# Graph attention and expert routing on one core: the norm moved ahead of a gather, and the count products in rounded numbers

## The chip, the cores and the metric

The kernel runs on one core of one Trainium2 chip. The metric is the time of one execution on the device in microseconds. Before the change it is 2438.89 us, the median of three runs (2437.89 to 2439.96).

## The reference

The input is x (10000 rows of 1024 numbers) with 10000 edges (src, dst). Cut to what is computed:

```
xn = layernorm(x);  h = xn @ W
e  = exp(-leaky_relu(al[src] + ar[dst]))
x  = x + elu(segment_sum(e * h[dst], src) / (segment_sum(e, src) + 1e-5))
y  = layernorm(x)
scores = softmax(y @ gate_w + gate_b);  weights, indices = top_k(scores, 2)     # 8 experts
routed = sum over the 2 chosen experts of weights * swiglu_expert(y)
x + mean over 2 shared experts of swiglu_shared(y) + routed
```

The numbers are float32 throughout.

## The kernel before

The work has three stages, one after the other. In the **edge stage** (up to about 1100 us) 79 tiles of 128 edges are gathered, weighted, multiplied by W and added into a table `acc` in device memory. In the **routing stage** (to about 1760 us) 79 tiles of 128 rows of x each get their row of `acc`, are normalised, go through the two shared experts, and are put into lists by the pair of experts that they chose. In the **expert stage** tiles of the lists are gathered, run through their two experts, and added to the output. The change touches the routing stage alone.

Every engine has its own instruction list. The order is written out by hand in the function `route_step(j, c)` that each engine has; step c works on several tiles at once, each at another point of its way. The middle of the stage is a loop of 16 turns (`ROUTE_LOOP`) of four steps; a few steps before and after it are written out. Engines wait for each other through counting semaphores. An instruction that waits holds back everything behind it on its engine, and so do DMAs on the queue of the engine that issues them.

The way of one tile t through step numbers:

- SyncE loads its 128 row numbers into `where_t` (`load_where`, L457, six steps ahead) and the tile of x (L454, five ahead). It also stores the output tile (L466), the normalised rows (`normed<-xn`) and, once a group, the chosen weights (`store_chosen`, L490), for which it waits until GpSimd has put them in order.
- GpSimd gathers the rows of `acc` by `where_t` into `acc_t` (`gather_acc`, L673, five steps ahead). It waits for x1 of the tile before last (`x1_ready`) and for `where_t`.
- VectorE works out the divisor (`weight`, L1264 to L1270), for which the gather must have landed; ScalarE takes exp (L955) and relu (L959) of the gathered rows; VectorE puts x1 together in L1280 and L1285 and writes minus the mean in L1289, which signals `x1_ready`.
- ScalarE squares x1 (L964, with the sum), GpSimd works out the norm from the sum in three small instructions (`power_of`, L715, L718, L720), ScalarE normalises (`normalize`, L974).
- TensorE transposes the rows (L1658), multiplies by the shared experts' weights and the gate (L1672, L1674), transposes the gated unit (L1681), and makes the output product `dp` (L1692). VectorE adds it to x1 (`shared_out`, L1312, the tile z) and forms the gated unit (L1296, L1299).

In a step, ScalarE's order is: copies of the transposes (L994, L981), square (L964), gates and tanh, exp (L955), normalise (L974), relu (L959). VectorE's is: z (L1312), gated unit, x1 (L1280, L1285, L1289), low half of the transposed unit (L1305), divisor (L1264), and then one part for a group of four tiles: `pick` in the steps with c mod 4 = 2 (the largest gates), `classify` with 3 (a row of 64 classes per token, one of them 1, into `in_class`, L1349), `weigh` with 0, `put_in_list` with 1.

Once in four steps TensorE runs `place_rows(g)` ahead of the output product: the place of each token in the list of its class is the number of tokens of that class before it. Three kinds of product add up in one bank: `earlier_rows` times all four `in_class` tiles (L1642, 256 columns), `all_ones` times one earlier tile for the later ones (L1646, 192, 128 and 64 columns), and `all_ones` times the running count (L1649). GpSimd adds the four tiles to the running count (`count`, L697, L704) and scatters the token numbers into the lists (`write_list`, L743).

GpSimd's order within a step is:

```
if is_tile(j, c + 5, TL) and (not isinstance(j, int) or c >= -3):
    gather_acc(j, c + 5)
if is_tile(j, c + 3, TL):
    power_of(j, c + 3)
```

and then the fourth scatter of a group or `count`, the other scatters, and `order_weights` (L683 to L691).

Of the kernel before, what the change touches and what calls it, by code (L numbers as in the profile page):

```python
# [97 lines left out]
def build(nc, x, idx, keys, where0, w, a, up, gate_b, b1, b2, dn, ob, out):  # L98
# [19 lines left out]
    with whole:  # L118
# [67 lines left out]
        with tables:  # L186

            first = tile(tables, "first", [P, NE, D], f32r)
            with route:
# [34 lines left out]
                probs = tile(route, "probs", [P, 2, GROUP])  # L224
                swap = tile(route, "swap", [P, 3, GROUP])
                pair = tile(route, "pair", [P, 3, GROUP])
                in_class = tile(route, "in_class", [P, GROUP, NC])
                placed = tile(route, "placed", [P, GROUP, NC])
                place_f = tile(route, "place_f", [P, GROUP])
                place_idx = tile(route, "place_idx", [P, GROUP], i32)  # L230
# [20 lines left out]
                row_no = tile(route, "row_no", [P, 1])  # L251
                new_row = tile(route, "new_row", [P, 1])
                beyond = tile(route, "beyond", [P, 1])
                earlier_rows = tile(route, "earlier_rows", [P, P])
                earlier_classes = tile(route, "earlier_classes", [P, 2, NC])
                all_ones = tile(route, "all_ones", [P, P])
                counted = tile(route, "counted", [P, P])

            with expert:
# [300 lines left out]
        def _(pool):  # L560
# [133 lines left out]
            def count(g):  # L694
                pool.wait_ge(S["placed_done"], g + 1)
                if in_group(g) == GROUP:
                    order.done(pool.tensor_tensor(out=two_classes[:, :, :], in0=in_class[:, 0:2, :],  # L697
                                                  in1=in_class[:, 2:4, :], op=ALU.add))
                    order.wait()
                    parts = [two_classes[:, i, :] for i in range(2)]  # L700
                else:
                    parts = [in_class[:, i, :] for i in range(in_group(g))]
                for i, part in enumerate(parts):
                    last = pool.tensor_tensor(out=counted[:, 0:NC], in0=counted[:, 0:NC], in1=part, op=ALU.add)  # L704
                    if i < len(parts) - 1:
                        order.done(last)
                        order.wait()
                last.then_inc(S["counted_ready"], 1)
# [37 lines left out]
                    ).then_inc(S["list_written"], 16)  # L746

            def route_step(j, c):
                if is_tile(j, c + 5, TL) and (not isinstance(j, int) or c >= -3):
                    gather_acc(j, c + 5)  # L750
                if is_tile(j, c + 3, TL):
                    power_of(j, c + 3)
                if is_group(j, c, 8) and not at_end(j + (c - 8) // GROUP):
                    write_list(j + (c - 8) // GROUP, 3)
                if is_group(j, c, 4):
                    g = j + (c - 4) // GROUP
                    count(g)
                    if at_end(g):
                        if not is_last(g):
                            order_weights(g)  # L760
                        for i in range(in_group(g)):
                            write_list(g, i)
                        if is_last(g):
                            order_weights(g)
                for i in range(GROUP - 1):
                    if is_group(j, c, 5 + i) and not at_end(j + (c - 5 - i) // GROUP):
                        write_list(j + (c - 5 - i) // GROUP, i)
                if is_group(j, c, 5) and not at_end(j + (c - 5) // GROUP):
                    order_weights(j + (c - 5) // GROUP)

            def constants():

                pool.iota(tok_ids[:, :], pattern=[[P, TL]], base=0, channel_multiplier=1)
                for out_, pattern in ((class_no, [[1, NC]]), (class_row, [[CAP, NC]]),
# [4 lines left out]
                          allow_small_or_imprecise_dtypes=True)  # L779
                pool.iota(row_no[:, :], pattern=[[1, 1]], base=0, channel_multiplier=1,  # L780
                          allow_small_or_imprecise_dtypes=True)
                for t in (earlier_rows[:, :], earlier_classes[:, 0, :], earlier_classes[:, 1, :], all_ones[:, :],
                          new_row[:, :]):
                    pool.memset(t, 1.0)
                pool.memset(beyond[:, :], 0.0)
# [2 lines left out]
                pool.iota(tok_ids[:, TL - 1:TL], pattern=[[1, 1]], base=N - P, channel_multiplier=1)  # L788
                pool.iota(counted[0:1, 0:NC], pattern=[[CAP * P, NC]], base=0, channel_multiplier=0,
                          allow_small_or_imprecise_dtypes=True)  # L790
                pool.affine_select(out=earlier_rows[:, :], in_=earlier_rows[:, :], compare_op=ALU.is_gt, fill=0.0,
                                   base=0, pattern=[[1, P]], channel_multiplier=-1)
                for i, base in ((0, 0), (1, 1)):
                    pool.affine_select(out=earlier_classes[:, i, :], in_=earlier_classes[:, i, :],
# [331 lines left out]
        def _(dve):  # L1126
# [204 lines left out]
            def classify(g):  # L1331

                n = in_group(g)
                wait(dve, S["chosen_stored"], g * 16)
                dve.wait_ge(S["picked"], g + 1)
                order.done(dve.tensor_copy(chosen[:, 0:n, 2:4], top_at[:, 0:n, 0:2]))
                order.wait()
                dve.tensor_tensor(out=swap[:, 0, 0:n], in0=chosen[:, 0:n, 2], in1=chosen[:, 0:n, 3], op=ALU.is_lt)
                dve.tensor_tensor(out=pair[:, 0, 0:n], in0=chosen[:, 0:n, 2], in1=chosen[:, 0:n, 3], op=ALU.min)
                order.done(dve.tensor_tensor(out=pair[:, 1, 0:n], in0=chosen[:, 0:n, 2], in1=chosen[:, 0:n, 3],  # L1340
                                             op=ALU.add))
                order.wait()
                order.done(dve.scalar_tensor_tensor(out=pair[:, 2, 0:n], in0=pair[:, 0, 0:n], scalar=NE - 1.0,
                                                    in1=pair[:, 1, 0:n], op0=ALU.mult, op1=ALU.add))
                order.wait()
                wait(dve, S["counted_ready"], g)
                if isinstance(g, int) and g == 0:
                    dve.wait_ge(S["const_ready"], 4)
                of_class = dve.tensor_tensor(out=in_class[:, 0:n, :],  # L1349
                                             in0=class_no[:, :].unsqueeze(1).to_broadcast([P, n, NC]),  # L1350
                                             in1=pair[:, 2, 0:n].unsqueeze(2).to_broadcast([P, n, NC]),
                                             op=ALU.is_equal)
                if n < GROUP:
                    order.done(of_class)
                    order.wait()
                    of_class = dve.tensor_scalar(out=in_class[:, n - 1, :], in0=in_class[:, n - 1, :],
                                                 scalar1=new_row[:, :], scalar2=None, op0=ALU.mult)
                of_class.then_inc(S["class_ready"], 1)

# [15 lines left out]
            def put_in_list(g):  # L1375

                n = in_group(g)
                dve.wait_ge(S["placed_done"], g + 1)
                order.done(dve.tensor_tensor(out=placed[:, 0:n, :], in0=in_class[:, 0:n, :],
                                             in1=tg[:, 0:n * NC].rearrange("p (i c) -> p i c", i=n), op=ALU.mult))  # L1380
                order.wait()
                dve.sem_inc(S["placed_seen"], 1)
# [204 lines left out]
        def _(pe):  # L1587
# [46 lines left out]
            def place_rows(g):  # L1634
# [9 lines left out]
                for i in range(n - 1):  # L1644
# [1 line left out]
                    pe.matmul(tg[:, (i + 1) * NC:n * NC], all_ones[:, :],  # L1646
                              in_class[:, i, :].unsqueeze(1).to_broadcast([P, later, NC]),
                              start=False, stop=False, skip_group_check=True)
                last = pe.matmul(tg[:, 0:n * NC], all_ones[:, :],  # L1649
                                 counted[:, 0:NC].unsqueeze(1).to_broadcast([P, n, NC]), start=False, stop=True)  # L1650
                last.then_inc(S["placed_done"], 1)

# [42 lines left out]
            def count_tiles():  # L1695

                pe.wait_ge(S["counted_ready"], GROUPS)
                pe.wait_ge(S["gate_ready"], TL)
                pe.matmul(pu[:, 1, 0:P], counted[:, :], all_ones[:, :], start=True, stop=True
                          ).then_inc(S["counts_done"], 1)  # L1700
                pe.wait_ge(S["tiles_ready"], 1)
                pe.matmul(pu[:, 1, P:2 * P], tiles_of[:, :].to_broadcast([P, P]),
# [150 lines left out]
```

## Time and profile before

| | before |
|---|---|
| median of the runs | 2438.89 us |
| profiled execution, whole | 2440.23 us |
| its span, first to last instruction | 2438.1 us |
| granted clock of TensorE, mean | 0.984 |
| TensorE busy | 2266.4 us (93%) |
| VectorE busy | 1730.1 us (71%) |
| GpSimd busy | 1443.3 us (59%) |
| ScalarE busy | 1289.2 us (53%) |

The span is the time from the first to the last instruction of the profiled execution; the execution as a whole is 2.1 us longer. Busy time counts an engine's computing instructions; matmuls overlap, so a busy TensorE is not one at its peak. In the rows, L-numbers are lines of the kernel, an arrow points from what is read to what is written, and the text behind "idle before" in brackets says how long the engine stood before that instruction and what ended the wait.

### The profile page before, as it was taken

Reading aid. Unit: us, or ns where it says so; the run is one execution under the profiler, and the core shown is the slowest. Engines: PE = TensorE matmul, PEld = TensorE weight load, DVE = VectorE, ACT = ScalarE, POOL = GpSimd, SP = SyncE. Lnnn points to the kernel's source line nnn. Section 1 sums busy time; section 2 is a strip of 40 time slices with the busy share of each in tenths; the row PEclk is TensorE's granted clock in tenths of the full one; section 3 lists DMA queues with packets and bytes.
Section 4 is the critical chain, followed back from the end, with each engine's and each line's share of the span. In section 5 each row is a group of like instructions: output and inputs, shape, how many; then the busy total and the mean of one; then the engine's idle time right before and its main releaser. Section 6 shows DMA issues by size and latency. Waiting matters only on the chain.

```text
span 2438.1 us, 44971 instructions
## 1 busy us (share of the span) xinstructions
PE 2266.4 (93%) x11705; PEld 1882.9 (77%) x11706; DVE 1730.1 (71%) x4881; ACT 1289.2 (53%) x1898; POOL 1443.3 (59%) x1508
## 2 busy tenths in 40 slices
PE   3999999999999999995999999998789999999997
PEld 2888888888888888884777777776668788878886
DVE  8667666676666666634777777776668888888886
ACT  3233233232232222326777777776467777777775
POOL 5555555555545555533555565555468777777775
PEclk9999999999999999997999999999889999999999
DMA  5444444545555565546778788878634677777540
GB/s 196 132 146 126 155 149 135 161 137 159 162 148 167 154 165 167 152 111 220 235 238 252 252 251 251 244 242 281 188 83 93 142 169 165 160 173 166 116 88 6
DMA packets 191571, 410.60 MB, mean 168 GB/s; under 512 B 74906, under 2 KB 94814, under 8 KB 191466
## 3 DMA queue, kind: packets, MB, share of 16 engines
q0 software_dynamic: 83248, 206.89, 34.8%
q1 hardware_dynamic: 107226, 199.08, 25.7%
q10 hardware_dynamic: 1056, 4.19, 0.7%
q14 instruction: 29, 0.24, 0.0%
q8 instruction: 12, 0.20, 0.0%
HBM read 254.05 MB, written 228.91 MB: 198 GB/s over the span
## 4 chain that ended last, share of the span: by engine, by line
PE 59%; DMA 11%; issue 11%; DVE 7%; POOL 6%; ACT 2%; SPq 1%; POOLq 1%; DVEq 1%; ACTq 0%
PE hp L1594 36%; DMA rows_t<-normed,tok_T 6%; PE agg L1612 6%; PE pu L1755 4%; DMA where_t<-where 4%; PE tp L1744 2%; PE pu L1756 2%; DVE glu_e L1555 2%; PE dp L1692 2%; PE pu L1672 2%; POOL acc_t L673 1%; POOL listed L743 1%; DVE x L1280 1%; DVE sum_t L1511 1%; POOL of_row L718 1%
## 5 line engine op out<-in xcount | busy, mean ns | idle before, releaser
L1594 PE MATMUL hp<-w_hi,aggT_hi 128*128 128x512 f32 x1264 | 402.9, 400 | 0.0
L1594 PE MATMUL hp<-w_hi,aggT_lo 128*128 128x512 f32 x1264 | 397.0, 395 | 0.0
L1594 PE MATMUL hp<-w_lo,aggT_hi 128*128 128x512 f32 x1264 | 396.9, 395 | 0.0
L1672 PE MATMUL pu<-up_sh,xnT 128*128 128x264 f32 x1264 | 311.5, 390 | 1.1 <-ACT xnT L981 1.1
L1594 PEld LDWEIGHTS hp<-w_hi,aggT_lo 128*128 128x128 f32 x1264 | 236.9, 187 | 58.0
L1594 PEld LDWEIGHTS hp<-w_lo,aggT_hi 128*128 128x128 f32 x1264 | 236.9, 187 | 57.2
L1594 PEld LDWEIGHTS hp<-w_hi,aggT_hi 128*128 128x128 f32 x1264 | 231.4, 188 | 50.8
L1672 PEld LDWEIGHTS pu<-up_sh,xnT 128*128 128x128 f32 x1264 | 236.2, 192 | 40.4 <-ACT xnT L981 1.5
L856 POOL DMA_INDIRECT out<-sum_t,tok_T x105 | 167.3, 1593 | 114.5 <-DVE sum_t L1511 93.6
L906 ACT ACTIVATE x_e<-dst_rows,affine 128x1024 f32<-128x1024 f32 x79 | 98.4, 1245 | 244.5 <-DVE affine L1208 244.5
L576 POOL DMA_INDIRECT src_rows<-in_x,edge_idx x79 | 98.2, 1243 | 197.9 <-DMA src_keys<-in_keys 184.6
L603 POOL DMA_INDIRECT where<-edge_no_two,first_idx_two x79 | 81.9, 1037 | 214.0 <-DVE first_idx_two L1202 206.7
L673 POOL DMA_INDIRECT acc_t<-acc,where_t x79 | 82.7, 1047 | 193.7 <-DVE of_row L1289 103.2
L918 ACT ACTIVATE result<-hp 128x1024 f32<-128x1024 f32 x79 | 80.9, 1025 | 194.7 <-PE hp L1594 194.7
L1612 PEld LDWEIGHTS agg<-same,x_e 128*128 128x128 f32 x1264 | 156.0, 195 | 26.1 <-ACT x_e L906 10.9
L1511 DVE SCALAR_TENSOR_TENSOR sum_t<-tg,w_two,sum_t 128x1024 f32<-128x1024 f32 x104 | 133.3, 1282 | 58.8 <-ACT sum_t L1079 58.3
L1612 PE MATMUL agg<-same,x_e 128*128 128x128 f32 x1264 | 157.0, 278 | 18.7 <-ACT x_e L906 18.7
L1194 DVE TENSOR_SCALAR of_edge<-where_e_two 128x1 f32<-128x1 int32 x79 | 12.1, 154 | 207.0 <-DMA where_e_two<-where,edge_idx 207.0
L1755 PE MATMUL pu<-up_hl,x_hi 128*128 128x512 f32 x424 | 157.8, 410 | 0.1
L1755 PE MATMUL pu<-pair_up,x_hi 128*128 128x512 f32 x416 | 151.0, 401 | 0.3 <-issue 0.3
L616 POOL DMA_INDIRECT acc<-result,add_idx_two x79 | 128.2, 1622 | 35.1 <-ACT add_idx_two L920 20.1
L904 ACT ACTIVATE of_edge<-of_edge 128x1 f32<-128x1 f32 x79 | 16.0, 203 | 244.7 <-DVE of_edge L1189 244.7
(242 smaller groups left out, 5892.6 us busy)
## 6 DMA issues: line engine op xcount, KB each, us to landing
acc<-result SPq DMA_DIRECT2D x79, 520.0 KB, 4.9
x_in<-in_x SPq DMA_DIRECT2D x79, 512.0 KB, 4.0
normed<-xn SPq DMA_DIRECT2D x78, 512.0 KB, 4.6
out<-z_t SPq DMA_DIRECT2D x78, 512.0 KB
up_raw<-in_up SPq DMA_DIRECT2D x18, 287.0 KB, 5.2
src_keys<-in_keys SPq DMA_DIRECT2D x79, 64.0 KB, 2.9
w_raw<-in_w SPq DMA_DIRECT2D x8, 512.0 KB, 9.0
first<-down_d SPq DMA_DIRECT2D x1, 4096.0 KB, 17.5
```

The costliest lines, as they stand in the source:

```text
L576: pool.indirect_dma_start(out=rows[:, s, :], out_offset=None, in_=x, in_offset=bass.IndirectOffsetOnAxis(ap=edge_idx[s][:, col:col + 1], a ...
L603: pool.indirect_dma_start(out=where, out_offset=bass.IndirectOffsetOnAxis(ap=first_idx[s][:, :], axis=0), in_=edge_no[s][:, :], in_offset= ...
L616: pool.indirect_dma_start(out=acc, out_offset=bass.IndirectOffsetOnAxis(ap=add_idx[s][0:n, :], axis=0), in_=result[0:n, s, :], in_offset=N ...
L673: pool.indirect_dma_start(out=acc_t[:, c % 2, :], out_offset=None, in_=acc, in_offset=bass.IndirectOffsetOnAxis(ap=where_t[c % 4][:, :], a ...
L856: pool.indirect_dma_start(out=out, out_offset=bass.IndirectOffsetOnAxis(ap=tok_T[:, t:t + 1], axis=0), in_=sum_t[:, u, :], in_offset=None, ...
L906: act.activation(x_e[:, s, :], dst_rows[:, s, :], ACT.Identity, scale=affine[:, 0:1], bias=affine[:, 1:2]).then_inc(S["xe_ready"], 1)
L918: act.activation(result[:, s, 0:D], hp[s][:, :], ACT.Copy).then_inc(S["hp_free"], 1)
L1511: dve.scalar_tensor_tensor(out=sum_t[:, u, :], in0=outputs_of(j, c)[1], scalar=w_two[:, c % 4, 1:2], in1=sum_t[:, u, :], op0=ALU.mult, op1 ...
L1594: mm = pe.matmul(out_ap[:, c0:c1], left, right[:, c0:c1], start=s, stop=e)
L1612: pe.matmul(agg[:, d * P:(d + 1) * P], x_e[:, s, d * P:(d + 1) * P], same[:, s, :], start=True, stop=True)
L1672: pe.matmul(to, xnT[:, u, d, :], up_sh[:, d, :], start=d == 0, stop=False)
L1755: pe.matmul(pu[:, 0, :], x_hi[:, u, d, :], own, start=d == 0, stop=False, skip_group_check=True)
```

## The change

GpSimd's two calls in `route_step` change places. `in_class`, `earlier_rows` and `all_ones` become tiles of the rounded type f32r, in which a product is made in one instruction; readers that need plain float32 read the same bits as f32. L1642 and L1646 thereby take two rounded operands, while L1649 and the two products at the end of the stage stay plain. The values are 0 and 1, which the rounded type holds exactly.

```diff
@@ tiles
-                in_class = tile(route, "in_class", [P, GROUP, NC])
+                in_class = tile(route, "in_class", [P, GROUP, NC], f32r)
-                earlier_rows = tile(route, "earlier_rows", [P, P])
+                earlier_rows = tile(route, "earlier_rows", [P, P], f32r)
-                all_ones = tile(route, "all_ones", [P, P])
+                all_ones = tile(route, "all_ones", [P, P], f32r)
@@ GpSimd, count(g)
-                    order.done(pool.tensor_tensor(out=two_classes[:, :, :], in0=in_class[:, 0:2, :],
-                                                  in1=in_class[:, 2:4, :], op=ALU.add))
+                    order.done(pool.tensor_tensor(out=two_classes[:, :, :], in0=in_class[:, 0:2, :].bitcast(f32),
+                                                  in1=in_class[:, 2:4, :].bitcast(f32), op=ALU.add))
@@ GpSimd, route_step(j, c)
+                if is_tile(j, c + 3, TL):
+                    power_of(j, c + 3)
                 if is_tile(j, c + 5, TL) and (not isinstance(j, int) or c >= -3):
                     gather_acc(j, c + 5)
-                if is_tile(j, c + 3, TL):
-                    power_of(j, c + 3)
@@ VectorE, put_in_list(g)
-                order.done(dve.tensor_tensor(out=placed[:, 0:n, :], in0=in_class[:, 0:n, :],
+                order.done(dve.tensor_tensor(out=placed[:, 0:n, :], in0=in_class[:, 0:n, :].bitcast(f32),
@@ TensorE, place_rows(g)
-                last = pe.matmul(tg[:, 0:n * NC], all_ones[:, :],
+                last = pe.matmul(tg[:, 0:n * NC], all_ones[:, :].bitcast(f32),
                                  counted[:, 0:NC].unsqueeze(1).to_broadcast([P, n, NC]), start=False, stop=True)
...
```

## Rows read from the trace of the kernel before

**Rows 1.** Busy time by stretch, the routing loop: busy and instruction count per engine, clock, DMA share, GB/s.
```profile
1165.00:1640.00 475.00, 444.48 (x2223) 360.21 (x2221) 359.63 (x1121) 366.90 (x564) 279.02 (x438) 1.00 0.81 244
```
**Rows 2.** Waits, then one group by line, of the same stretch (us, times, longest).
```profile
ACT xn L974 <- POOL of_row L720: 61.3, 60, 2.8
...
DVE x L1285 <- ACT acc_t L959: 32.0, 38, 2.6
...
L1264 DVE TENSOR_SCALAR den<-acc_t 128x1 f32<-128x1 f32 x61 | 9.0, 147 | 10.8 <-DMA acc_t<-acc,where_t 10.5
```
**Rows 3.** Timeline of VectorE (start us, us, engine, line, operation).
```profile
1129.79 0.15 DVE L1289 TENSOR_SCALAR of_row<-x_sum 128x1 f32<-128x1 f32 x1
...
1417.52 0.15 DVE L1289 TENSOR_SCALAR of_row<-x_sum 128x1 f32<-128x1 f32 x1
...
1421.28 1.22 DVE L1312 SCALAR_TENSOR_TENSOR z_t<-dp,x 128x1024 f32<-128x1024 f32 x1 [1.35 <-PE dp L1692]
...
1425.93 0.15 DVE L1289 TENSOR_SCALAR of_row<-x_sum 128x1 f32<-128x1 f32 x1
...
1428.86 1.23 DVE L1312 SCALAR_TENSOR_TENSOR z_t<-dp,x 128x1024 f32<-128x1024 f32 x1
...
1433.30 0.15 DVE L1289 TENSOR_SCALAR of_row<-x_sum 128x1 f32<-128x1 f32 x1
...
1440.61 0.15 DVE L1289 TENSOR_SCALAR of_row<-x_sum 128x1 f32<-128x1 f32 x1
...
1443.18 1.23 DVE L1312 SCALAR_TENSOR_TENSOR z_t<-dp,x 128x1024 f32<-128x1024 f32 x1 [0.49 <-PE dp L1692]
```
**Rows 4.** Timeline of ScalarE, the pick pass.
```profile
1434.55 0.19 ACT L964 ACTIVATION_READ_ACCUMULATOR exp_y<-x,of_row 128x1 f32 x1
```
**Rows 5.** Timeline of GpSimd, the pick pass and the next gather.
```profile
1434.60 1.05 POOL L673 DMA_INDIRECT acc_t<-acc,where_t  x1 [0.71 <-issue]
1435.73 0.19 POOL L715 TENSOR_SCALAR of_row<-of_row 128x1 f32<-128x1 f32 x1
...
1436.65 0.19 POOL L720 TENSOR_TENSOR of_row<-of_row 128x1 f32<-128x1 f32 x1
1437.49 1.11 POOL L743 DMA_INDIRECT listed<-tok,place_idx  x1 [0.64 <-issue]
1442.23 1.03 POOL L673 DMA_INDIRECT acc_t<-acc,where_t  x1 [3.64 <-ACT exp_y L964]
```
**Rows 6.** Timeline of TensorE, `place_rows` and the output product behind it.
```profile
1417.48 0.59 PE L1642 MATMUL tg<-in_class,earlier_rows 128*128 128x256 f32 x2
1417.91 0.88 PE L1646 MATMUL tg<-in_class,all_ones 128*128 128x192 f32 x6
1418.63 0.65 PE L1649 MATMUL tg<-counted,all_ones 128*128 128x256 f32 x2
1418.93 0.81 PE L1692 MATMUL dp<-shared_hi,gT_hi 128*128 128x512 f32 x2
```
**Rows 7.** Timeline of TensorE in the expert stage, rounded products.
```profile
2002.66 0.28 PE L1756 MATMUL pu<-up_hl,x_lo 128*128 128x256 f32 x1
2002.78 0.39 PE L1755 MATMUL pu<-up_hl,x_hi 128*128 128x512 f32 x1
```
**Rows 8.** Timeline of GpSimd in the first steps of the stage.
```profile
1132.93 0.86 POOL L720 TENSOR_TENSOR of_row<-of_row 128x1 f32<-128x1 f32 x1
```
**Rows 9.** Landing of the gather L673: list pass, pick pass, all 79.
```profile
DMA to landing us min/median/max: 4.8/4.8/4.8
...
DMA to landing us min/median/max: 6.3/6.3/6.3
...
DMA to landing us min/median/max: 4.1/5.9/7.9
```
**Rows 10.** Busy time by stretch around SyncE's wait, columns as in rows 1.
```profile
1430.67:1434.67 4.00, 3.66 (x21) 3.03 (x21) 3.11 (x8) 3.44 (x7) 3.02 (x7) 1.00 0.06 21
1434.67:1448.67 14.00, 13.32 (x68) 10.74 (x67) 11.42 (x39) 11.04 (x19) 6.97 (x10) 1.00 0.97 318
```

More of the change, by code:

```diff
@@ L701, in count @@
                 else:
-                    parts = [in_class[:, i, :] for i in range(in_group(g))]
+                    parts = [in_class[:, i, :].bitcast(f32) for i in range(in_group(g))]
                 for i, part in enumerate(parts):
@@ L781, in constants @@
                           allow_small_or_imprecise_dtypes=True)
-                for t in (earlier_rows[:, :], earlier_classes[:, 0, :], earlier_classes[:, 1, :], all_ones[:, :],
+                for t in (earlier_rows[:, :].bitcast(f32), earlier_classes[:, 0, :], earlier_classes[:, 1, :], all_ones[:, :].bitcast(f32),
                           new_row[:, :]):
@@ L790, in constants @@
                           allow_small_or_imprecise_dtypes=True)
-                pool.affine_select(out=earlier_rows[:, :], in_=earlier_rows[:, :], compare_op=ALU.is_gt, fill=0.0,
+                pool.affine_select(out=earlier_rows[:, :], in_=earlier_rows[:, :].bitcast(f32), compare_op=ALU.is_gt, fill=0.0,
                                    base=0, pattern=[[1, P]], channel_multiplier=-1)
@@ L1355, in classify @@
                     order.wait()
-                    of_class = dve.tensor_scalar(out=in_class[:, n - 1, :], in0=in_class[:, n - 1, :],
+                    of_class = dve.tensor_scalar(out=in_class[:, n - 1, :], in0=in_class[:, n - 1, :].bitcast(f32),
                                                  scalar1=new_row[:, :], scalar2=None, op0=ALU.mult)
@@ L1698, in count_tiles @@
                 pe.wait_ge(S["gate_ready"], TL)
-                pe.matmul(pu[:, 1, 0:P], counted[:, :], all_ones[:, :], start=True, stop=True
+                pe.matmul(pu[:, 1, 0:P], counted[:, :], all_ones[:, :].bitcast(f32), start=True, stop=True
                           ).then_inc(S["counts_done"], 1)
```

## Prediction

> **What bounds the kernel now.** I read the busy times by stretch first. The routing loop (1165 to 1640 us of the span) keeps TensorE busy for 444.48 of 475 us and the DMA engines for 0.81 of it, at the full clock (1.00, the 2.4 GHz level) [rows 1]. No engine of the other three comes near. Then the waits: inside that loop ScalarE stands before the normalisation (L974) for 61.3 us until GpSimd's norm (L720) is there, and VectorE before L1285 for 32.0 us until ScalarE's relu (L959) [rows 2]. So there is a ring besides TensorE. I then followed it in the timelines, from one end of L1289 ("x ready") to the next. x is ready at 1433.45 (row start plus 0.15) [rows 3]. ScalarE squares until 1434.74 [rows 4], but GpSimd started the gather at 1434.60 and is in it for 1.05 us, so its three norm instructions run only from 1435.73 to 1436.84 [rows 5]. Then L974, L959, L1285 and L1289, and x is ready again at 1440.76 [rows 3]: 7.31 us.
>
> Four such passes make a group, named here by what VectorE does for the group after x: weigh (x at 1417.67; TensorE has `place_rows` in it), list (1426.08), pick (1433.45), classify (1440.76). The first three take 8.41, 7.37 and 7.31 us [rows 3]. The stretch of 475 us holds 61 tiles (the count in the L1264 row, [rows 2]), so a group is 31.15 us on average and the classify pass the rest, about 8.1.
>
> **TensorE's part: the count products.** In `place_rows` the stream of L1642, L1646 and L1649 runs from 1417.48 to 1418.93, 1.45 us: L1642 is 0.43, L1646 0.72, L1649 0.30 until the next product [rows 6]. L1649 stays plain f32. L1642 is 256 columns wide, and a rounded product of 256 columns takes 0.12 us from start to start [rows 7]: saves 0.31. Rounded products narrower than 256 columns (L1646: 192, 128, 64) are in no row. Bounds: they run at the pace of now (saves nothing) or each in no more than the 0.12 of the 256 wide one (0.72 to 0.36, saves 0.36); a gain beyond that, to column count alone, would be 0.72 to 0.18. I take the middle, about 0.2, because the weight load of each stays and the rows say nothing nearer. Total 0.5 a group, ends 0.3 and 0.85. It lies on the path in the weigh pass, since L1692 (dp) follows directly [rows 6]: z starts 3.61 us after x there (1421.28) and x comes 4.6 us behind z (next part), so the pass is 8.2 as a rule (this one has 0.2 more) and falls to 7.7.
> The Trainium skill (TensorE: Matmul & The Clock Gate, section Back-to-back issue gap) puts a product with its weight load at about 81 ns for 128 columns. By that estimate L1646 would be 0.24 us and the whole saving 0.8; no row of this trace shows it.
>
> VectorE writing in_class in the rounded type and GpSimd reading it costs nothing that I can name: the instructions stay as many and as wide, bounds -0.1 and +0.1 a group, value 0.
>
> **The norm ahead of the gather: what it gives.** The square ends at x+1.29 [rows 3, 4]. Norm from x+1.4 (0.1 for the signal) for 1.11 us, done at x+2.5, where it is x+3.39 in the pick pass now. In the classify pass the gather waits on top for its `where_t` rows (the gather at 1442.23, x+1.5, [rows 5]), so more is given there. The ring without that wait is 7.31-0.88 = 6.45 us, below TensorE and VectorE. What is late next is VectorE: from the start of L1312 (z) at 1428.86 to x ready at 1433.45 are 4.6 us [rows 3], and z starts at about x+2.45, behind the output product (1443.18 less 1440.76 is 2.42, [rows 3]). A plain pass is then 7.05, the pick pass 7.17 (its MAX8 part needs the gates), the list pass stays 7.37 because its list work delays z by itself.
> In the start of the stage, where no group work runs, the norm ends at 1133.79 [rows 8], x+3.85 (x at 1129.94, [rows 3]), which with the ring's rest (7.31-3.39 = 3.92) makes passes of 7.8; at x+2.5 three of them come down to about 7.0: some 2.7 us once.
>
> **What it costs: the gather is issued later.** Now it starts at x+0.9 to x+1.6, beside the square. Afterwards it is queued behind the norm: x+2.5 and 0.65 us of issue ahead of a GpSimd DMA (0.64 in the row of L743, [rows 5]), so x+3.15, about 2.1 us later. Behind it on GpSimd stand the list scatter, the count and the weights' order; they have room (VectorE's L1285 holds the weights' order back in any case). Who waits for its landing is VectorE's L1264, right after the next x, and everything behind that in VectorE's order: group work, z, gated unit, next x. It needs the data at next x+0.12. Landings: 4.8 us from the issue in the list pass, 6.3 in the pick pass, and 4.1/5.9/7.9 (least, median, most) over all 79 [rows 9]. Today it lands mostly in time: 10.5 us of waiting at L1264 in the whole loop [rows 2].
> Is the landing shorter when it starts later? The DMA engines are full (share 0.97 over 14 us) except for one hole of 4 us per group (0.06) [rows 10], in which SyncE stands before the store of the chosen weights. The Trainium skill (DMA: Bandwidth & Descriptors, section Queues, rings and completion order) says that each DMA engine takes turns between the queues that have work. The trace agrees: the gather of the list pass, with one load beside it, lands in 4.8 us, that of the pick pass, issued into SyncE's burst, in 6.3 [rows 9]. So I take 6.2 for the pick pass (the burst lasts), 6.2 for the classify pass, 5.3 for the weigh pass (the load is nearly through by then), 4.5 for the list pass.
>
> With W the wait for the landing (landing minus last pass minus 0.12), the classify pass is W+6.55 (z at 1443.18 waited 0.49 for the product, so VectorE's den and classify work ended at x+1.93, [rows 3]; 4.6 from z), the weigh pass W+5.75 or 7.7, the list pass 7.37+W, the pick pass 7.17 or W+6.4.
> Pick: 7.17. Classify: W = 3.15+6.2-0.12-7.17 = 2.06, pass 8.6. Weigh: W = 0.6, hidden behind the count products, 7.7. List: W = 3.15+5.3-0.12-7.7 = 0.6, pass 8.0. Pick: W below 0. Sum 31.45, against 31.15 to 31.2 now: +0.25 a group. A gain in the count products is eaten by the W of the list pass next to it. Sixteen groups: +4; the start -2.7; the last `place_rows` -0.5. Net +1 us.
> The profiled execution took 2440.23 us with a span of 2438.1 (2.1 outside it); the median of the runs is 2438.89, 1.3 lower. I put the +1 on the median: 2440.
>
> **Rivals.**
> (A) *The ring's gain wins: faster.* A gather issued later meets an emptier queue; the classify gather has the load behind it, the next stores are only starting. For: 4.1 as the lowest and 4.8 with one load. Against: the share of 0.97 over 14 us [rows 10]. With 5.2 for pick, 5.0 elsewhere: W = 1.06, 0.43, 0.33: 7.6+7.7+7.7+7.17 = 30.2, -1.0 a group, 16 groups and the start -19: 2420. With 4.5 everywhere 29.3: about -33, 2406.
> (B) *The late gather becomes the bound: slower.* One mechanism: the gather issued in the pick pass lands after the next x and holds VectorE before the classify work, and the next one before the list work. It decides from landings of about 6.2 us on. If they are at the median 5.9 in the weigh pass and 0.7 and 0.8 above it in the pick and classify passes, which meet the burst: W = 2.46 gives 9.0; 7.7; W = 1.2 gives 8.6; 7.17: 32.45, +1.25 a group, +20-3: 2456. At the upper end, 7.3 for pick and no gain on the narrow products, 33.3: 2470.
> (C) *It does nothing:* another wait, the `where_t` rows or SyncE's hole, fixes the group at 31.1 whatever GpSimd's order. For: the hole stays and everything in a group is tied to it. Then only L1642 and the start count: 2436.
>
> **Chances.** No change with the trade even: 0.38, its own range 2430 to 2450 (0.22 within 0.2% of 2438.9, that is 2434 to 2444, about what a measurement can tell; 0.07 below, 0.09 above). (A) 0.31. (B) 0.27. (C) 0.04, within. Faster 0.07+0.30 = 0.37, within 0.27 (0.01 of A with it), slower 0.36. The range takes in A down to 2410 and B up to 2464.
>
> **What would show it.** Right: L974's wait on L720 falls by more than half; L1285's wait on L959 in plain passes is gone; L715 starts at x+1.4 and L673 at x+3.1; L1264's wait on the gather grows from 10.5 us in the loop to some 40; L1642 takes half as long or less per product. The widths of L1646 tell whether narrow rounded products gain. Wrong: if L1264's wait stays under 15 us, landings got shorter and (A) holds; if it passes 60, (B). If x to x is 31.1 per group with hardly any wait at L1264, (C).

## The result, and the profile after

The changed kernel takes 2482.68 us in the median (2472.41 to 2489.91, 4 runs) against 2439.43 us of the kernel before beside it: a ratio of 1.0175, interval 1.0157 to 1.0192, 43 us slower. Its profiled execution has a span of 2481.6 us.

The stretch of the routing loop, with the columns of [rows 1], and then the waits that answer to [rows 2], both of the changed kernel:

```profile
1165.00:1640.00 475.00, 412.10 (x2007) 335.29 (x2007) 337.17 (x1050) 343.01 (x524) 249.69 (x405) 0.97 0.75 228
```
```profile
DVE den L1264 <- DMA acc_t<-acc,where_t: 66.2, 31, 4.6
...
PE tg L1681 <- DVE glu_t L1299: 49.0, 24, 3.8
...
ACT xn L974 <- POOL of_row L720: 4.5, 10, 1.1
DVE x L1285 <- ACT acc_t L959: 1.6, 5, 0.7
```

The two waits that the change was to remove are gone: 4.5 us where 61.3 were, 1.6 where 32.0 were [rows 2]. But VectorE now stands 66.2 us for the landing of the gather (10.5 before), and TensorE 49.0 for the gated unit behind it. In 475 us TensorE issues 2007 products, 2223 before [rows 1]. Some 60 of the 216 fewer are no loss, since a rounded product is one instruction and a plain one two, four fewer in each group; the rest is work that was not reached. The DMA engines are less busy (0.75 against 0.81).

One pair of passes shows the chain. It is one of the longest: the second of them, a classify pass, takes 11.17 us, where the mean is 9.86 and the shortest 8.74. The timelines of the changed kernel, VectorE first:

```profile
1350.72 0.15 DVE L1289 TENSOR_SCALAR of_row<-x_sum 128x1 f32<-128x1 f32 x1
...
1357.78 0.15 DVE L1289 TENSOR_SCALAR of_row<-x_sum 128x1 f32<-128x1 f32 x1
...
1362.64 0.15 DVE L1264 TENSOR_SCALAR den<-acc_t 128x1 f32<-128x1 f32 x1 [4.51 <-DMA acc_t<-acc,where_t]
...
1368.95 0.15 DVE L1289 TENSOR_SCALAR of_row<-x_sum 128x1 f32<-128x1 f32 x1
```

then GpSimd:

```profile
1353.83 0.18 POOL L720 TENSOR_TENSOR of_row<-of_row 128x1 f32<-128x1 f32 x1
1354.68 1.15 POOL L673 DMA_INDIRECT acc_t<-acc,where_t  x1 [0.67 <-issue]
```

and TensorE:

```profile
1366.38 0.47 PE L1681 MATMUL tg<-ident,glu_t 128*128 128x128 f32 x1 [3.85 <-DVE glu_t L1299]
1366.65 1.91 PE L1658 MATMUL tp<-ident,xn 128*128 128x128 f32 x8
1368.35 2.03 PE L1672 MATMUL pu<-up_sh,xnT 128*128 128x264 f32 x6
...
1370.34 0.28 PE L1642 MATMUL tg<-in_class,earlier_rows 128*128 128x256 f32 x1
1370.46 0.42 PE L1646 MATMUL tg<-in_class,all_ones 128*128 128x192 f32 x3
1370.71 0.68 PE L1649 MATMUL tg<-counted,all_ones 128*128 128x256 f32 x2
1371.04 0.82 PE L1692 MATMUL dp<-shared_hi,gT_hi 128*128 128x512 f32 x2
```

x is ready at 1350.87. GpSimd ends the norm at 1354.01 and issues the gather at 1354.68, x+3.81. The next x comes after only 7.06 us, at 1357.93. VectorE then stands at L1264 until 1362.64. Everything behind it in its list is late, so the next x comes at 1369.10, 11.17 us later. TensorE has stood 3.85 us before L1681, and afterwards the same eight transposes take 1.91 us and the six products of L1672 take 2.03, where the transposes take 1.03 us at full clock (in e7 below). The busy time by stretch of the changed kernel gives the reason (the last three columns are granted clock, DMA share, GB/s):

```profile
1349.00:1363.00 14.00, 13.02 (x63) 10.24 (x61) 8.05 (x31) 8.48 (x14) 8.13 (x17) 1.00 0.68 207
1363.00:1369.00 6.00, 2.62 (x11) 2.52 (x12) 5.54 (x14) 4.12 (x6) 0.68 (x1) 0.75 1.03 330
...
1367.00:1368.00 1.00, 1.00 (x7) 1.00 (x6) 0.78 (x2) 0.17 (x1) 0.00 (x0) 0.50 1.06 420
```

From 1363 to 1369 the granted clock is 0.75 in the mean, and 0.50 in the microsecond from 1367: it fell to the half (1.2 GHz) level for a part of the stretch, after TensorE had stood. The Trainium skill (TensorE: Matmul & The Clock Gate, section Part 1: The HAM clock gate) says that activity releases the throttle and idling brings it back; the trace agrees.

SyncE's queue in the changed kernel, around the same time, its wait in the whole loop, and the landing of the gather of 1354.68:

```profile
1353.01 0.41 SPq L490 DMA_DIRECT2D normed<-chosen  x1
1353.61 0.36 SPq L466 DMA_DIRECT2D normed<-xn  x1
1354.23 0.33 SPq L466 DMA_DIRECT2D out<-z_t  x1
1354.76 0.52 SPq L457 DMA_DIRECT2D where_t<-where  x1
1355.47 1.05 SPq L454 DMA_DIRECT2D x_in<-in_x  x1
```
```profile
SPq L490 <- POOL chosen L691: 118.3, 14, 9.1
```
```profile
DMA to landing us min/median/max: 7.9/7.9/7.9
```

Before 1353.01 it had issued nothing since 1343.99, since it stood before the store of the chosen weights, as it does once a group. The gather of 1354.68 goes out among three transfers of 512 KB and lands 7.9 us later.

The means of the passes below are worked out from the rows of L1289 between 1165 and 1640 us of each profile (13 to 16 groups); W is the wait at L1264 for the gather in the same stretch.

| kernel | weigh | list | pick | classify | group | W, us |
|---|---|---|---|---|---|---|
| before | 8.21 | 7.45 | 7.51 | 8.12 | 31.29 | 10.5 |
| changed | 8.42 | 8.16 | 7.10 | 9.86 | 33.54 | 66.2 |
| e1 swap only | 10.01 | 7.15 | 7.19 | 10.52 | 34.87 | 74.2 |
| e2 rounded only | 7.61 | 7.92 | 7.59 | 8.02 | 31.14 | 22.6 |
| e3 changed, store later | 8.39 | 8.20 | 7.65 | 7.88 | 32.12 | 58.8 |
| e4 rounded, store later | 7.46 | 7.61 | 7.70 | 7.20 | 29.97 | 3.0 |
| e5 late but in pick | 8.65 | 7.67 | 8.50 | 7.28 | 32.10 | 39.0 |
| e6 late in pick alone | 8.20 | 7.49 | 7.06 | 9.46 | 32.21 | 49.4 |
| e7 changed, idle filled | 7.76 | 8.70 | 7.28 | 9.39 | 33.14 | 61.8 |
| e8 e4, weights first | 7.46 | 7.60 | 7.31 | 7.27 | 29.64 | 5.6 |
| e9 changed, half gathers | 7.62 | 7.89 | 7.06 | 8.46 | 31.03 | 33.8 |
| e10 rounded, half gathers | 7.46 | 7.62 | 7.72 | 7.22 | 30.01 | 1.8 |
| e11 store later, plain | 8.21 | 7.42 | 7.51 | 7.19 | 30.33 | none |

A group is 2.25 us longer than before, and sixteen of them are 36 of the 43 us. Over the whole stage, from the first x to the last, the two profiles differ by 37.7 us (654.6 against 616.8). Another 5.4 us lie between the last x and the end (712.6 against 707.2), mostly in the expert stage, which the change does not touch; in the other profiles that stretch takes 703 to 711 us, and the difference there is not explained by anything below.

### The profile page after: what moved, and what is told of

The parts are those of the page before. It is cut to its first block, busy times and chain, and to the rows that moved or that the text cites. A ratio compares the mean times of both kernels' runs of the same rounds, so it can differ in the third digit from the quotient of the medians.

```text
span 2481.6 us, 44813 instructions
## 1 busy us (share of the span) xinstructions
PE 2263.1 (91%) x11626; PEld 1880.5 (76%) x11627; DVE 1724.1 (69%) x4881; ACT 1290.3 (52%) x1898; POOL 1428.5 (58%) x1508
## 4 chain that ended last, share of the span: by engine, by line
PE 55%; DMA 18%; issue 10%; DVE 10%; POOL 3%; ACT 2%; DVEq 1%; POOLq 1%; SPq 0%; ACTq 0%
PE hp L1594 36%; DMA acc_t<-acc,where_t 7%; DMA rows_t<-normed,tok_T 6%; PE agg L1612 6%; PE pu L1755 4%; PE tp L1744 2%; DVE glu_e L1555 2%; PE pu L1756 2%; DMA listed<-tok,place_idx 2%; DVE x L1280 1%; DVE sum_t L1511 1%; DVE z_t L1312 1%; POOL of_row L718 1%; PE tp L1658 1%; DMA normed<-chosen 1%
## 5 line engine op out<-in xcount | busy, mean ns | idle before, releaser
L1672 PE MATMUL pu<-up_sh,xnT 128*128 128x264 f32 x1264 | 317.6, 396 | 1.1 <-ACT xnT L981 1.1
L1672 PEld LDWEIGHTS pu<-up_sh,xnT 128*128 128x128 f32 x1264 | 241.5, 197 | 42.2 <-ACT xnT L981 1.5
L1511 DVE SCALAR_TENSOR_TENSOR sum_t<-tg,w_two,sum_t 128x1024 f32<-128x1024 f32 x104 | 133.3, 1282 | 62.2 <-ACT sum_t L1079 61.8
L1079 ACT ACTIVATE sum_t<-dp,w_two 128x1024 f32<-128x1024 f32 x104 | 116.0, 1115 | 56.4 <-PE tg L1783 55.6
L835 POOL DMA_INDIRECT rows_t<-normed,tok_T x105 | 116.2, 1107 | 45.5 <-issue 40.1
```

Source lines behind the costliest of these rows:

```text
L835: pool.indirect_dma_start(out=rows_t[:, u, :], out_offset=None, in_=normed, in_offset=bass.IndirectOffsetOnAxis(ap=tok_T[:, t:t + 1], axis=0),
L1079: act.activation(sum_t[:, c % 2, :], outputs_of(j, c)[0], ACT.Identity, scale=w_two[:, c % 4, 0:1]).then_inc(S["left_ready"], 1)
L1511: dve.scalar_tensor_tensor(out=sum_t[:, u, :], in0=outputs_of(j, c)[1], scalar=w_two[:, c % 4, 1:2], in1=sum_t[:, u, :], op0=ALU.mult, op1 ...
L1672: pe.matmul(to, xnT[:, u, d, :], up_sh[:, d, :], start=d == 0, stop=False)
```

## Experiments: which part of the change costs

**e1_swap_only** takes the order of the changed kernel and leaves the products plain.

```diff
+                if is_tile(j, c + 3, TL):
+                    power_of(j, c + 3)
                 if is_tile(j, c + 5, TL) and (not isinstance(j, int) or c >= -3):
                     gather_acc(j, c + 5)
-                if is_tile(j, c + 3, TL):
-                    power_of(j, c + 3)
```

> GpSimd's two calls change places, all products stay plain. Theory L (late landing): the gather is issued 2.3 us later, lands after the next x and holds VectorE, and all of the loss of 43 us comes from that; the rounded products gave something back, at most 0.75 us in each of 20 groups, 15 us. So 2483 to 2498 us, the wait at L1264 for the gather at 70 us or more. Theory R (the rounded type is what costs, in VectorE's writes or in its readers): within 0.5% of before, 2430 to 2450, L1264 waiting less than 30 us.

Measured: 2499.35 us, ratio 1.0203 (1.0166 to 1.0240), against 2445.64 us before on that chip. W is 74.2 us in the loop. The loss is that of the swap. The weigh pass is the longest of all kernels here (10.01): it has the plain count products again, and the clock is 0.94 in the mean of the loop, against 0.97 in the changed kernel.

**e2_rounded_only** is the complement: the changed kernel with the two calls of GpSimd in their old order.

> The gather stays ahead of the norm, the products are rounded as in the changed kernel. Theory L: faster than before by what the weigh pass gives, up to 0.75 us in 16 to 20 groups; 2424 to 2432 us if TensorE's products are on the path there, 2439 if the ring through GpSimd's norm takes it back. The landing wait at L1264 stays near 10 us. Theory R: slower than before, 2460 to 2490.

Measured: 2443.07 us, ratio 0.9989 (0.9978 to 1.0001): no change that can be told. The weigh pass did fall, 8.21 to 7.61, and the list pass rose, 7.45 to 7.92, with W going from 10.5 to 22.6, where I had expected it to stay near 10. What the products gave was spent at the landing of the weigh pass's gather, as the prediction said of the pair. Theory R, a cost of the rounded type, falls with both runs.

## Experiments: why the gather lands too late

**e3_after_store_later** and **e4_rounded_store_later** move one store of SyncE. e3 has the order of the changed kernel, e4 the old one; both have rounded products.

```diff
-                if is_group(j, c, 5) and not at_end(j + (c - 5) // GROUP):
-                    store_chosen(j + (c - 5) // GROUP)
+                if is_group(j, c, 6) and not at_end(j + (c - 6) // GROUP):
+                    store_chosen(j + (c - 6) // GROUP)
```

> The changed kernel, with SyncE's store of the chosen weights (L490) one step later, where the weights are already there. Theory S (a share of the late landings comes from SyncE: it stands for 8 us before that store and then issues its loads and stores in a burst, into which the gather of the pick pass falls with 7.5 to 8 us): the pick gather lands in 5 to 6.5 us, the classify pass falls from 9 to 11 us to 8 to 8.5, TensorE's clock in the loop comes back to 1.00, and the time falls by 20 to 40 us, to 2443 to 2463. Rival: the landing is long because the gather is simply late and the DMA engines are shared with the next stores; then the time falls by less than 10 us, 2473 or more.

> Rounded products, the gather ahead of the norm, the store of the chosen weights one step later. Theory S: the load of where_t is no longer issued late, so the gather of the classify pass no longer waits for it, and the classify pass falls from 8.1 to 7.3 us: 16 groups by 0.8 = 13 us below e2_rounded_only, 2410 to 2420. Rival (DMA bound: the hole is needed, the queue is full otherwise and the gathers land later): equal to e2_rounded_only or slower.

Measured: e3 2458.44 us, ratio 1.0057 (1.0039 to 1.0075); e4 2418.93 us, ratio 0.9888 (0.9871 to 0.9905). Moving the store takes 1.2% off the changed kernel: the classify pass falls from 9.86 to 7.88, and the longest landing in the loop from 10.4 us to 7.4. The gathers of the pick pass land in 5.7 us in the mean, where they took 7.2, and those of the classify pass in 5.2 instead of 6.8. These are the landings of L673 in the changed kernel (1165 to 1640 us):

```profile
DMA to landing us min/median/max: 4.0/5.7/10.4
```

and in e3:

```profile
DMA to landing us min/median/max: 4.1/5.5/7.4
```

The median hardly moves; the tail goes. But W is still 58.8 us, now spread over all passes (0.6 to 1.4 us in each). Of e3's expectations the time was met; the clock in the loop came back only to 0.98, and the classify pass fell a little below the 8 to 8.5 us.

The four kernels with rounded products form a square, and it says how much of the loss the burst is. By the ratios, the swap costs 1.9% with the store where it was (1.0175 against 0.9989, 45 us) and 1.7% with the store moved (1.0057 against 0.9888, 41 us). Moving the store takes 29 us off the new order and 25 off the old one. So the burst costs both orders about the same, and it is not what the swap loses by: without it the later gather still misses the next x, and the old order's does not (W 3.0 us).

In e4 the old order gains because the gather of the classify pass no longer waits for `where_t`: it starts at x+0.98 in the median instead of x+1.8 as in e2, and that pass is 7.20 us instead of 8.02 (8.12 before). I had expected 13 us from this; it is 25, as the weigh and list passes lose their waits too (W was 22.6 in e2). Its loop, columns as in [rows 1]:

```profile
1165.00:1640.00 475.00, 451.14 (x2251) 364.11 (x2250) 375.34 (x1176) 379.96 (x586) 285.38 (x458) 1.00 0.90 256
```

The DMA engines run at a share of 0.90 there, the gathers land in 5.2 us in the median, and W is 3.0. A fuller DMA does not by itself bring late landings; the burst did.

**e5_pick_gather_first** and **e6_pick_gather_last** split the swap by pass. e5 has `c % 4 == 2` for the condition, e6 `c % 4 != 2`. (The lines behind it are three further down in both.)

```diff
+                gather_first = c % 4 == 2
+                if gather_first and is_tile(j, c + 5, TL) and (not isinstance(j, int) or c >= -3):
+                    gather_acc(j, c + 5)
                 if is_tile(j, c + 3, TL):
                     power_of(j, c + 3)
-                if is_tile(j, c + 5, TL) and (not isinstance(j, int) or c >= -3):
+                if not gather_first and is_tile(j, c + 5, TL) and (not isinstance(j, int) or c >= -3):
                     gather_acc(j, c + 5)
```

> The changed kernel, but in the steps with c mod 4 = 2 (the pick pass) the gather is ahead of the norm again. Theory L (the loss is the landing of the pick pass's gather, which meets SyncE's burst, holds VectorE before the classify work and idles TensorE so long that its clock halves): the classify pass falls from 9 to 11 us to 7.3 to 8, the clock in the loop is 1.00, L1264 waits 30 us or less in the loop, and the time is 2425 to 2445. Rival (every late gather costs alike): a quarter of the loss comes back, about 2470.

> The complement: rounded products, the gather behind the norm in the pick pass alone, ahead of it in the other three. Theory L: nearly the whole loss is there, 2465 to 2485, L1264 waits 50 us or more. Rival (every late gather costs alike): a quarter of the loss, about 2450.

Measured: e5 2466.93 us, ratio 1.0107 (1.0075 to 1.0139); e6 2454.06 us, ratio 1.0047 (1.0032 to 1.0063). My theory that the loss is the pick pass's gather missed both times, and the rival had the times right (2470 and 2450). The table shows why. In e5 the classify pass is short, 7.28, and its own late gather now lands behind the next x: the weigh pass gets the wait. The pick pass grows to 8.50, since GpSimd's list work starts behind a late gather and ends in the pick pass. In this one of e5 (x ready at 1282.10) the weights are in order 2.5 us after x, and the norm ends 6.4 us after it:

```profile
1284.35 0.21 POOL L691 TENSOR_TENSOR chosen<-swap,chosen 128x4 f32<-128x4 f32 x1
1285.27 1.06 POOL L673 DMA_INDIRECT acc_t<-acc,where_t  x1 [0.71 <-issue]
...
1288.31 0.19 POOL L720 TENSOR_TENSOR of_row<-of_row 128x1 f32<-128x1 f32 x1
```

By the ratios one late gather a group costs 0.6% over e2, 14 us (e6), and three cost 1.2%, 29 us (e5); all four cost 45. A wait that is taken out of one pass moves to the next late gather.

**e9_half_gather_behind** and **e10_half_gather_ahead** shorten the transfer itself, in the changed order and in the old one. Both leave half of each gathered row out (520 of 1040 numbers), and the divisor with it.

```diff
-                    out=acc_t[:, c % 2, :], out_offset=None, in_=acc,
+                    out=acc_t[:, c % 2, 0:ROW // 2], out_offset=None, in_=acc.rearrange("r (h c) -> (r h) c", h=2),
```

and `EPS_ROW` in L1264 becomes 1.0.

> The changed kernel with gathers of half a row (520 of 1040 numbers; the row sum is left out and the divisor is a constant, so the routing stage's values are others, its instructions the same). Theory L (the swap loses only by the landing, and would win without it): the gather lands 1.5 to 2.5 us earlier, the classify pass falls from 9.9 to 7.3 to 8.3, the wait at L1264 in the loop to 25 us or less, TensorE's clock there to 1.00, and the time is 2415 to 2435. Rival (something else in the swap costs): the time stays above 2460.

> The same half gathers with the gather ahead of the norm, as e2_rounded_only otherwise. Theory L: here the landing was no bound, so little changes against e2 apart from a shorter stretch of the gather in front of the norm: 2425 to 2443, and so e9 is level with it or up to 15 us faster. Rival: e10 is 20 us or more faster than e9 because the swap costs beyond the landing.

Measured: e9 2436.69 us, ratio 0.9989 (0.9973 to 1.0006); e10 2416.12 us, ratio 0.9907 (0.9890 to 0.9924). By the ratios, halving the bytes takes 45 us off the changed kernel and 20 off e2. The tokens are routed by other values then, but in the profiles 44 and 22 us of it lie between the first x and the last. It closes part of the gap between the orders (from 45 us to 20), not all of it. The waits of e9 in the loop and the landings of its gathers:

```profile
DVE den L1264 <- DMA acc_t<-acc,where_t: 33.8, 23, 3.2
```
```profile
DMA to landing us min/median/max: 3.1/4.4/7.2
```

With half the bytes the landing is 1.3 us shorter in the median, not half, so it still misses: the gather of the pick pass starts at x+3.25 and lands 5.7 us later in the median, near x+9, and the next x is there at x+7.06. The classify pass is W+6.4 with its W of 2.1, 8.46. The number of e10's rival, 20 us between the two, is what was measured, and e9's rival, a time above 2460, is out. My own figures missed: W should have been 25 us or less, the landing 1.5 to 2.5 us shorter, e9 at most 2435 and level with e10. And I had expected little from the half gathers in the old order, 2425 to 2443 us; they gave 20 us, with the classify pass at 7.22, as when the store was moved. The reason of e10's rival does not follow from that, since W is still three times what it is in the kernel before: a landing short enough to fit was not reached. Whether the swap costs anything beyond the landing stays open: no run has the early norm without a late landing.

## Experiments: the clock, the products, and GpSimd's order

**e7_filled_idle** keeps TensorE at work in the long wait of the changed kernel. Twelve products that nobody reads are added.

```diff
                 if is_tile(j, c, TL):
+                    if c % 4 == 0 and not isinstance(j, int):
+                        pe.wait_ge(S["inv_ready"], j * 4 + c + 4)
+                        for i in range(12):
+                            pe.matmul(tg[:, HALF + P:D], earlier_rows[:, :], shared_hi[:, 0:HALF - P],
+                                      start=True, stop=True)
                     transpose_glu(j, c)
```

> The changed kernel, and TensorE makes 12 products of 384 columns that nobody reads in the loop's classify pass, between the divisor (inv_ready) and the transposition of the gated unit, that is, inside the wait it has there. They take about 2 us. Theory K (a part of the loss is TensorE's clock, which falls after that wait of 3 to 4 us): the clock in the loop is 1.00, the weigh passes of 9.3 us fall to 7.6, and the time falls by 8 to 20 us against the changed kernel, to 2463 to 2475. Rival (the clock costs nothing on the path, or the fill delays the transposition): no change or slower, 2480 to 2495.

Measured: 2474.13 us, ratio 1.0119 (1.0086 to 1.0153), against 1.0175 (1.0157 to 1.0192) without the fill, about 14 us less by the ratios (the intervals leave 4 to 23). The wait at L1264 stays (61.8 us), and the weigh pass falls from 8.42 to 7.76. In its timeline the transposes behind the fill take 1.03 us again where they took 1.91:

```profile
1398.57 2.45 PE L1716 MATMUL tg<-shared_hi,earlier_rows 128*128 128x384 f32 x12
1400.86 0.27 PE L1681 MATMUL tg<-ident,glu_t 128*128 128x128 f32 x1
1400.97 1.03 PE L1658 MATMUL tp<-ident,xn 128*128 128x128 f32 x8
```

More work on TensorE made the kernel faster. How much of the 43 us was the clock is less certain. In the two profiles the whole group is only 0.40 us shorter with the fill, 6 us in 16 groups: weigh 0.66 and classify 0.47 less, but list 0.54 and pick 0.18 more. So it is 14 us by the times and 6 by the passes.

The passes of the changed kernel show where the clock's cost goes. In seven groups of the loop the first 4 us of the weigh pass are at the full clock; it takes 7.55 to 7.8 us, and the list pass behind it then waits 1.0 to 1.5 us for its gather: together 15.9 to 16.5 us. In five groups the granted clock is 0.86 to 0.93 over that stretch, the weigh pass takes 9.2 to 9.3 us, and the list pass, its gather landed by then, only 7.1 to 7.2: together 16.35 to 16.6, hardly more. But behind so short a list pass GpSimd is late, the gather of the pick pass starts at x+3.8 to 4.3 instead of x+3.25, and lands 7.4 to 8.0 us later. The next classify pass is 10.4 to 11.2 us in these five groups and 8.7 to 10.3 in the other nine, and the weigh pass behind it is long again, 8.9 to 9.3 us. (In two more groups both the weigh and the list pass are long, 18.2 to 18.3 us together.) With the fill one group in fourteen is of the kind with the short list pass. This is read from the two profiles; no run tests it by itself.

**e11_store_later_plain** is the kernel before with the store moved as in e3 and nothing else.

> The kernel before with nothing changed but SyncE's store of the chosen weights one step later: plain products, gather ahead of the norm. Theory T (the rounded products gave nothing in e2 because the ring and the wait for where_t took it back; with that wait gone TensorE's weigh pass is on the path): 16 to 20 groups by 0.75 slower than e4, 2429 to 2435, ratio 0.994 to 0.997. Rival (the products are never on the path): equal to e4, ratio 0.989.

Measured: 2423.31 us, ratio 0.9933 (0.9921 to 0.9946). Against e4 (0.9888, 0.9871 to 0.9905) the rounded products are worth 0.45%, 11 us, and the weigh pass shows it: 8.21 with plain, 7.46 with rounded ones, of which the list and the pick pass take 0.19 each back. Theory T has the direction, and about the size (12 to 15 us); its own figures for this kernel, 2429 to 2435 us and a ratio from 0.994, were a little too high. In the kernel before they were worth nothing because the time went into the landing next to them.

**e8_weights_first** is e4 with `order_weights` ahead of the scatters in GpSimd's step.

```diff
+                if is_group(j, c, 5) and not at_end(j + (c - 5) // GROUP):
+                    order_weights(j + (c - 5) // GROUP)
                 for i in range(GROUP - 1):
                     if is_group(j, c, 5 + i) and not at_end(j + (c - 5 - i) // GROUP):
                         write_list(j + (c - 5 - i) // GROUP, i)
-                if is_group(j, c, 5) and not at_end(j + (c - 5) // GROUP):
-                    order_weights(j + (c - 5) // GROUP)
```

> Rounded products, gather ahead of the norm, SyncE's store one step later (as in e4), and GpSimd puts the weights in order ahead of the scatter in the list pass. GpSimd is then free about 1.5 us earlier, the gather of the pick pass starts at x+0.9 instead of x+1.6, its norm 0.6 earlier, and the pick pass falls from 7.72 to 7.2: 16 groups by 0.5, 8 us less than e4, 2408 to 2414. Rival (another bound takes over, VectorE's z and products): within 3 us of e4, 2416 to 2422.

> e8_weights_first once more, beside e11 on one chip: ratio 0.985 to 0.991 if the pick passes of 7.3 us in its profile hold, and so 2405 to 2419 us. If GpSimd's order in the list pass gives nothing, 0.989, as e4.

Measured: 2414.15 us, ratio 0.9895 (0.9860 to 0.9930), and again, beside e11 on one chip (e12), 2414.32 us, ratio 0.9899 (0.9883 to 0.9915). The pick pass does fall, from 7.70 to 7.31, but by the ratios e8 and e4 (0.9888) are the same; the 8 us that I had expected are not there. In the repeat's profile the classify pass holds a wait for the gather again, 7.41 us on average. Whether the order gives anything stays open.

The fastest kernels here are thus e4 and e8, 1.1% under the kernel before: the old order of GpSimd, rounded count products, and the store one step later.

## Why the prediction was wrong

It forecast no change, 2440 us, with a range up to 2464; the kernel took 2483. The mechanism that decided is rival (B), for which I put 2456 and 2470 at its upper end, at a chance of 0.27. At that upper end it has a landing of 7.3 us in the pick pass and a group of 33.3 us; the profile has 7.2 and 33.54.

- *The ring's gain*: right. The norm ended at x+2.5 as forecast or a little later (x+3.1 in the pair of passes above), the pick pass fell to 7.10 (7.17 forecast), and the waits of [rows 2] went.
- *The count products*: under-sized. I took 0.5 us a group; from 1370.34 to 1371.04 `place_rows` takes 0.70 where it took 1.45, so 0.75. L1642 takes 0.12 as in [rows 7], and the three narrow ones of L1646 0.25 together, 0.083 each. The three have 128 columns in the mean, and the Trainium skill (TensorE: Matmul & The Clock Gate, section Back-to-back issue gap) has 81 ns for 128 columns with the weight load; the trace agrees. I had the estimate of 0.8 from it and took the middle of my bounds instead.
- *The gather's issue*: nearly right, x+3.15 forecast, x+3.25 to 3.3 in most passes, and 3.8 to 4.3 in the pick passes of the long groups, where GpSimd came late out of the list pass.
- *The landing*: this term of the sum failed. I took 6.2 us for the pick pass, from one row with 6.3 [rows 9], 6.2 for the classify pass, 5.3 for the weigh pass and 4.5 for the list pass. In the kernel before, the means over the 15 groups of the loop are 6.6, 6.7, 5.9 and 4.7, so a single pass had been a poor measure; in the changed kernel they are 7.2, 6.8, 5.8 and 4.1, and 7.4 to 8.0 in the pick passes of the long groups. W before the classify work was 3.4 us on average, not 2.06, and the pass 9.86 instead of 8.6. The formula for it holds: 6.4 to 6.5 plus W on average in every kernel where that wait decides the pass (changed, e1, e3, e6, e7, e9). I had argued that the later gather meets SyncE's burst and then not raised its landing for it. e3 shows the burst to be the cause of the tail. It does not show it to be the cause of the loss: with the burst gone and landings of 5.2 to 5.7 us, a gather issued at x+3.25 still lands near x+8.5 to x+9 and the swap still costs 41 us.
- *A step left out*: TensorE's clock. I took the products behind the wait at full speed (weigh pass 7.7). After the wait it was granted half the clock for some microseconds, and the pass took 8.42 on average, 9.3 in the long groups. e7 prices it at 14 us by its time and 6 by its passes, since the list pass gives most of the weigh pass's excess back. I did not ask what the new wait would do to the clock.
- *The start of the stage*: -2.7 us forecast. There the passes did become short (6.51, 6.94 us), but one gather landed late and one pass took 10.69 us instead, with a wait of 5.19 us at L1264. It gave nothing; the seven passes ahead of the first weigh pass take 54.4 us where they took 52.9:

```profile
1126.15 0.15 DVE L1264 TENSOR_SCALAR den<-acc_t 128x1 f32<-128x1 f32 x1 [5.19 <-DMA acc_t<-acc,where_t]
```

By my own formula the terms come out so: classify +1.3, weigh +0.7, list +0.2, pick -0.1 against the forecast group of 31.45, together 2.1, and 16 groups make 33 of the 43 us that it missed by. The start makes 4 more (1.5 lost instead of 2.7 won), and 5 lie behind the last x, where no cause is known.

There was an early sign of the wait. The shortest landing of all 79 gathers was 4.1 us and the median 5.9 [rows 9]. Issued at x+3.15, these land at x+7.25 and x+9.05, and a pass of 7.05 needs the data at x+7.17. The earlier norm and the later gather could not both work: hardly any pass could become as short as forecast without a wait behind it. This alone does not give the sign of the whole, as the old passes had up to 1 us to give.

## What to carry to other kernels

When two instructions of one queue change places, price the one that moves back by its whole way, issue and landing, against the pass as it will be and not as it was; if even the least landing in the trace doesn't fit, a wait is certain, and its size goes by the mean landing over many passes, not by one row. Look for who blocks a DMA queue before reordering around it: moving one store that stood 7 to 9 us for its data gave 16 us by itself (e11) and 25 to 29 with rounded products, in either order of GpSimd. Before a cause is named for a loss, test whether the version without the loss pays for it as well. Saved time on one engine shows only when the wait next to it is gone: the same rounded products were worth nothing that can be told before the store was moved and 11 us after.

## What the runs showed of the hardware that I had not expected

- Rounded products narrower than 256 columns are faster than one of 256 (0.12 us): 192, 128 and 64 columns took 0.25 us together, 0.083 each, each with its weight load.
- A gather of half the bytes lands only 1.3 us earlier in the median (4.4 against 5.7 us).
- Twelve added products of 384 columns (2.45 us of TensorE's time in each group) made the changed kernel about 14 us faster by the times (6 by the passes); the transposes behind them ran at full clock.
- A wait of 3.85 us of TensorE was followed by transposes that took 1.91 us instead of 1.03.
